# Plain float32 blocks in tiles 0 and 1 of a two-layer interaction kernel, with new orders of the work around them

**Profiler page.** One profiled execution on the slowest core, in us unless ns is written; L12 is line 12 of the kernel. 1 busy time (PEld: TensorE's weight loads), 2 busy tenths in 40 slices (PEclk: granted clock), 3 DMA queues, 4 the chain that ended last, 5 costly groups with the idle time before them and its releaser, 6 DMA issues.

```text
span 283.8 us, 3052 instructions; the slowest of 8 cores (278.5 to 283.8 us)
## 1 busy us (share of the span) xinstructions
PE 260.4 (92%) x922; PEld 173.8 (61%) x922; DVE 234.2 (83%) x171; ACT 210.4 (74%) x230; POOL 243.4 (86%) x85
## 2 busy tenths in 40 slices
PE   0199898959999999999999999999999999999994
PEld 0043265545676758585858585767677676758673
DVE  0354999739997999989797999989779999894962
ACT  3054997748887889696969796969788887879530
POOL 4757589998899999999999999898989898989900
PEclk9999999998999999999999999999999999999999
DMA  5699799999698839695979397959777595000000
GB/s 128 107 226 236 143 204 251 222 227 223 173 225 200 207 77 226 163 218 141 225 156 210 69 211 172 218 135 219 159 186 147 124 212 145 0 0 2 1 0 0
DMA packets 22422, 43.94 MB, mean 155 GB/s; under 512 B 13667, under 2 KB 14453, under 8 KB 18566
## 3 DMA queue, kind: packets, MB, share of 16 engines
q1 hardware_dynamic: 20166, 41.14, 64.8%
q10 hardware_dynamic: 1216, 1.56, 2.8%
q0 software_dynamic: 1024, 1.05, 1.8%
HBM read 40.32 MB, written 2.10 MB: 149 GB/s over the span
## 4 chain that ended last, share of the span: by engine, by line
POOL 60%; issue 23%; PE 10%; DMA 3%; DVE 2%; ACT 1%; POOLq 0%; DVEq 0%
POOL zl L317 53%; POOL rows L308 6%; PE y L811 3%; PE y L874 2%; DMA rows<-in_table,table_rows 1%; PE y L880 1%; DMA zp<-rows 1%; DVE z L628 1%; POOL w1l L331 1%; PE other L952 1%; DMA id_base<-in_ids 1%; PE topA L790 1%; PE other L790 1%; POOL za L325 0%; PE y L790 0%
## 5 line engine op out<-in xcount | busy, mean ns | idle before, releaser
L317 POOL TENSOR_TENSOR zl<-z,zh 128x2048 fp32r<-128x2048 f32 x45 | 205.9, 4604 | 10.4 <-ACT zh L505 9.8
L685 DVE TENSOR_TENSOR z<-topA,xrot 128x2048 f32<-128x2048 f32 x48 | 109.2, 2275 | 0.0
L505 ACT ACTIVATE zh<-z 128x2048 fp32r<-128x2048 f32 x48 | 91.0, 1909 | 7.2 <-DVE z L685 7.2
L874 PE MATMUL y<-zh,w1h 128*128 128x512 f32 x192 | 76.2, 397 | 5.8 <-ACT zh L505 5.8
L488 ACT ACTIVATE topA<-y,cols 32x512 f32<-32x512 f32 (+1 forms) x96 | 62.2, 648 | 21.9 <-PE y L830 16.9
L874 PE MATMUL y<-zh,w1l 128*128 128x512 f32 x192 | 75.7, 394 | 0.0
L811 PE MATMUL y<-z,w 128*128 128x512 f32 x128 | 61.3, 623 | 0.2 <-DVE z L628 0.2
L880 PE MATMUL y<-zl,w1h 128*128 128x512 f32 x192 | 57.5, 422 | 0.2 <-POOL zl L317 0.2
L874 PEld LDWEIGHTS y<-zh,w1h 128*128 128x128 f32 x192 | 36.6, 191 | 15.2 <-ACT zh L505 5.3
L880 PEld LDWEIGHTS y<-zl,w1h 128*128 128x128 f32 x192 | 35.9, 188 | 14.5 <-issue 6.7
L874 PEld LDWEIGHTS y<-zh,w1l 128*128 128x128 f32 x192 | 36.7, 191 | 7.8
(11 more groups left out here) (63 smaller groups left out, 164.2 us busy)
## 6 DMA issues: line engine op xcount, KB each, us to landing
xrot<-x_rows SPq DMA_DIRECT2D x120, 256.0 KB, 6.0
xoth<-x_rows SPq DMA_DIRECT2D x56, 64.0 KB, 5.9
x_rows<-rows SPq DMA_DIRECT2D x31, 64.0 KB, 7.4
zps<-zqh SPq DMA_DIRECT2D x12, 64.0 KB, 5.4
z<-in_w ACTq DMA_DIRECT2D x1, 640.0 KB, 6.2
rows<-in_table,table_rows POOLq DMA_INDIRECT x32, 6.7
z<-in_w SPq DMA_DIRECT2D x1, 512.0 KB, 10.7
xlow<-x_rows SPq DMA_DIRECT2D x8, 64.0 KB, 6.7
```

Source lines behind the costliest of these rows:

```text
L317: nc.gpsimd.tensor_tensor(zl[:, i, :, :], z[:, i, :, :], zh[:, i, :, :].bitcast(F32), ALU.subtract).then_inc(z_low[i], 1)
L505: nc.scalar.activation(zh[:, i, :, :], z[:, i, :, :], ACT.Copy).then_inc(z_high[i], 1)
L685: nc.vector.tensor_tensor(z[:, i, :, :], hidden, x, ALU.mult).then_inc(z_made[i], 1)
L874: mm = nc.tensor.matmul(y1[:, t % 2, :], w[:, PAIR + UNIT * i + j, :], zh[:, i, j, :], start=False, stop=False)
```

**Starting point.**

| what | value |
|---|---|
| time, median of 3 (lowest to highest) | 287.54 us (286.81 to 287.67) |
| the profiled execution's own time | 285.65 us |
| its span on the slowest core (core 6) | 283.8 us, granted clock 0.994 |
| spans of the eight cores | 278.5 to 283.8 us |
| TensorE busy | 260.4 us (92%) |
| GpSimd busy | 243.4 us (86%) |
| VectorE busy | 234.2 us (83%) |
| ScalarE busy | 210.4 us (74%) |
| chain that ended last | GpSimd 60%, issue 23%, TensorE 10% |
| one layer-1 product block (VectorE, 128x2048) | 2275 ns, x48 |
| its rounding (ScalarE) | 1909 ns, x48 |
| its low part (GpSimd) | 4604 ns, x45 |

**Task.**

```python
def _cin(x, weights, biases):          # x: B, 32, 64
    hidden = x
    for i, (w, b) in enumerate(zip(weights, biases)):
        z = jnp.einsum('bhd,bfd->bhfd', hidden, x).reshape(B, hidden.shape[1] * F, D)
        y = jnp.einsum('bcd,oc->bod', z, w) + b[None, :, None]
        y = jax.nn.relu(y)
        if i != n_layers - 1:
            hidden, direct = (y[:, :size // 2, :], y[:, size // 2:, :])   # size 128
        else:
            direct = y
        finals.append(direct)
    return jnp.concatenate(finals, axis=1).sum(-1)

e = jnp.stack([tbl_0[ids[:, 0]], ..., tbl_31[ids[:, 31]]], axis=1)
h = jnp.concatenate([_cin(e, [w0, w1], [b0, b1]), dense_ctx], axis=1)
h = jnp.maximum(h @ W_top1 + b_top1, 0.0)
h = jnp.maximum(h @ W_top2 + b_top2, 0.0)
y = h @ W_top3
```

**Change tried.** In tiles 0 and 1 the first split block is no longer split: `layer1_raw` multiplies its products in float32 with float32 weights `w1r`, which lie in a part of the gathered rows' buffer that is filled only in tile 2 (the gathers there wait for `raw_done`). Its high and low weights are made later, in tile 0's list of work. In tile 0 VectorE takes the low part of block 1 behind the short one, where before it took that of block 0 (GpSimd then made block 1's); GpSimd has one low part in tile 0 and two in tile 1. The lists of all five engines are written out anew for tiles 0 and 1, and loads, gathers and the first set of layer-0 pairs move with them. From tile 2 on the lists are nearly as before.

```diff
@@ -39,6 +39,9 @@
 SPLIT = ((0, UNIT), (1, 0), (1, UNIT))
 NSPLIT = len(SPLIT)
 HALVED = PAIR + NSPLIT * UNIT
+RAW_TILES = 2
+SPLIT_AT = (PAIR + 2 * UNIT, PAIR, PAIR + UNIT)
+FIRST_RAW = 12
 
 
 LEFT0_STEP = 4
@@ -56,8 +59,8 @@
 SET_AT = (1, 3, 7, 11)
 PAIR_ROWS = HALF * PAIR_TILES
 STACK = 3 * PAIR_ROWS
-EARLY_GATHERS = 21
-LATE_GATHERS = (2, 2, 1, 1, 1, 1, 1, 1, 1)
+EARLY_GATHERS = 20
+LATE_GATHERS = (2, 2, 1, 1, 1, 1, 1, 1, 1, 1)
 FIRST_LOW_WEIGHTS_AT = 12
 SECOND_LOW_WEIGHTS_AT = 17
 WRITES_AT = {6: 0, 7: 0, 8: 1, 9: 1, 10: 2, 11: 3, 12: 4, 13: 5, 14: 8, 15: 9}
@@ -129,13 +132,15 @@
 
         flat = z[:, :, :, :].rearrange("p i j n -> p i (j n)")
         w0_ab = flat[:, 1, 0:2 * FIRST_KINDS * OUT].rearrange("p (e k o) -> p e k o", e=2, k=FIRST_KINDS)
-        w1s = flat[:, 2, 0:HALVED * OUT].rearrange("p (j o) -> p j o", j=HALVED)
+        w1s = flat[:, 2, 0:SPLIT_AT[0] * OUT].rearrange("p (j o) -> p j o", j=SPLIT_AT[0])
         w0_st = hA[:, :, :].rearrange("p m s -> p (m s)").rearrange("p (e k o) -> p e k o", e=2, k=PAIR_TILES)
 
 
         flat_rows = rows[:, :, :, :].rearrange("p t g d -> p (t g d)")
         wA = flat_rows[:, 0:2 * H1].rearrange("p (k n) -> p k n", k=2)
         wB = flat_rows[:, 2 * H1:2 * H1 + M1 * H2].rearrange("p (m n) -> p m n", m=M1)
+
+        w1r = flat_rows[:, FIRST_RAW * GATHERS * DIM:FIRST_RAW * GATHERS * DIM + UNIT * OUT].rearrange("p (j o) -> p j o", j=UNIT)
 
         xin = [zp[0:FIELDS, t, :] for t in range(SPREAD)]
         select_in = z0[0:2 * FIELDS, UNIT - 1, 0:SELECT]
...
@@ -243,6 +250,14 @@
 
             return bass.AP(x_dram.tensor, x_dram.offset + (t * X_ROWS + row) * N, [list(d) for d in dims])
 
+        def split_before(i, t):
+
+            return max(t - RAW_TILES, 0) if i == 0 else t
+
+        def weights_of(i):
+
+            return slice(SPLIT_AT[i], SPLIT_AT[i] + UNIT)
+
         def set_pairs_before(k):
 
             return sum(len(s) for s in SETS[:k])
...
@@ -325,33 +340,41 @@
                 nc.gpsimd.tensor_tensor(za[mine, 1, :], xlow[mine, :], xhigh[mine, :],
                                         ALU.mult).then_inc(alone_late_made, 1)
 
-            def low_weights(units):
-
-                pool.wait_ge(w1_high, 1 if units.start == 0 else 2)
-                nc.gpsimd.tensor_tensor(w1l[:, units, :], w1s[:, units, :], w1h[:, units, :].bitcast(F32),
+            def low_weights(units, source, nth):
+
+                pool.wait_ge(w1_high, nth)
+                nc.gpsimd.tensor_tensor(w1l[:, units, :], source, w1h[:, units, :].bitcast(F32),
                                         ALU.subtract).then_inc(w1_low, 1)
 
             for n in range(EARLY_GATHERS):
                 if n == FIRST_LOW_WEIGHTS_AT:
-                    low_weights(slice(0, PAIR + UNIT))
+                    low_weights(slice(0, PAIR + UNIT), w1s[:, 0:PAIR + UNIT, :], 1)
                 if n == SECOND_LOW_WEIGHTS_AT:
-                    low_weights(slice(PAIR + UNIT, HALVED))
+                    low_weights(weights_of(2), w1s[:, weights_of(2), :], 2)
                 gather(n)
             for t in range(TILES):
                 late = EARLY_GATHERS + sum(LATE_GATHERS[:t])
                 late = range(late, late + sum(LATE_GATHERS[t:t + 1]))
-                if t:
+                if t == 0:
+                    low1(2, t)
+                    low_weights(weights_of(0), w1r, 3)
+                    products_alone_late()
+                    for n in late:
+                        gather(n)
+                elif t < RAW_TILES:
+                    low1(1, t)
+                    for n in late:
+                        gather(n)
+                    low1(2, t)
+                else:
                     low1(0, t)
-                for n in late[0:1]:
-                    gather(n)
-                if t < LAST:
-                    low1(1, t)
-                for n in late[1:2]:
-                    gather(n)
-                if t == 0:
-                    products_alone_late()
-                if t < LAST:
-                    low1(2, t)
+                    if t == RAW_TILES:
+                        pool.wait_ge(raw_done, RAW_TILES)
+                    for n in late:
+                        gather(n)
+                    if t < LAST:
+                        low1(1, t)
+                        low1(2, t)
 
         @block.sync
         def _(sp):
@@ -388,35 +411,42 @@
                 write_x(sp, 1, copy)
             sp.wait_ge(x_written[0], 32)
             load_x(sp, 0, [1])
-            sp.dma_start(w1s[:, PAIR + UNIT:, :], w1_blocks[:, 2 * PAIR + UNIT:, :]).then_inc(w1_in[1], 16)
-            sp.wait_ge(x_written[1], 32)
-            load_x(sp, 1, [1])
+            sp.dma_start(w1s[:, PAIR + UNIT:, :], w1_blocks[:, 2 * PAIR + UNIT:2 * PAIR + 2 * UNIT, :]).then_inc(w1_in[1], 16)
+            sp.dma_start(w1r, w1_blocks[:, 2 * PAIR + 2 * UNIT:, :]).then_inc(w1r_in, 16)
             for t in range(2, 4):
                 sp.wait_ge(gathered[t], 16 * GATHERS)
                 for copy in range(2):
                     write_x(sp, t, copy)
+            sp.wait_ge(x_written[1], 32)
+            load_x(sp, 1, [1])
             sp.wait_ge(x_written[2], 32)
             sp.wait_ge(z0_made, 2)
             sp.wait_ge(alone_made, 1)
             load_other(sp, 2)
             load_x(sp, 2, [0])
+            sp.wait_ge(x_written[3], 32)
             load_alone(sp, 2)
-            sp.wait_ge(x_written[3], 32)
             load_alone(sp, 3)
+            sp.wait_ge(z0_made, 4)
+            sp.wait_ge(alone_made, 2)
+            load_other(sp, 3)
+            sp.wait_ge(plain_made, 1)
+            sp.wait_ge(short_made, 1)
+            sp.wait_ge(z_made[1], 1)
+            load_x(sp, 3, [0])
             load_x(sp, 2, [1])
             for t in range(4, EARLY_WRITES):
                 sp.wait_ge(gathered[t], 16 * GATHERS)
                 for copy in range(2):
                     write_x(sp, t, copy)
+            sp.wait_ge(z_made[0], 1)
+            sp.wait_ge(z_made[2], 1)
+            load_x(sp, 3, [1])
             for t in range(TILES):
                 u = t + X_SLOTS
-                if u < TILES:
+                if 0 < t and u < TILES:
                     sp.wait_ge(x_written[u], 32)
-                    if u - OTHER_SLOTS < SPREAD:
-                        sp.wait_ge(z0_made, 2 * (u - OTHER_SLOTS + 1))
-                        sp.wait_ge(alone_made, u - OTHER_SLOTS + 1)
-                    else:
-                        sp.wait_ge(other_ready, u - OTHER_SLOTS - SPREAD + 1)
+                    sp.wait_ge(other_ready, u - OTHER_SLOTS - SPREAD + 1)
                     load_other(sp, u)
                     sp.wait_ge(plain_made, t + 1)
                     sp.wait_ge(short_made, t + 1)
...
@@ -500,8 +530,8 @@
             def round1(i, t):
 
                 act.wait_ge(z_made[i], t + 1)
-                at_least(act, high_done[i], t)
-                at_least(act, z_low[i], t)
+                at_least(act, high_done[i], split_before(i, t))
+                at_least(act, z_low[i], split_before(i, t))
                 nc.scalar.activation(zh[:, i, :, :], z[:, i, :, :], ACT.Copy).then_inc(z_high[i], 1)
 
             def round_short(t):
@@ -543,10 +573,10 @@
                 rows_of = slice(0, PAIR_ROWS * len(SETS[k]))
                 nc.scalar.activation(zqh[rows_of, :], zq[rows_of, :], ACT.Copy).then_inc(set_high, 1)
 
-            def round_weights(units):
-
-                act.wait_ge(w1_in[0 if units.start == 0 else 1], 16)
-                nc.scalar.activation(w1h[:, units, :], w1s[:, units, :], ACT.Copy).then_inc(w1_high, 1)
+            def round_weights(units, source, loaded):
+
+                act.wait_ge(loaded, 16)
+                nc.scalar.activation(w1h[:, units, :], source, ACT.Copy).then_inc(w1_high, 1)
 
             act.dma_start(select_in, selection).then_inc(select_loaded, 16)
             act.dma_start(w0_ab, w0_pairs).then_inc(w0_in, 16)
...
@@ -574,21 +604,36 @@
             act.wait_ge(cols_in, 16)
             hidden_out(0, 0)
             keep_rights(1, 1)
-            round_weights(slice(PAIR + UNIT, HALVED))
+            round_weights(weights_of(2), w1s[:, weights_of(2), :], w1_in[1])
             hidden_out(0, 1)
-            for t in range(TILES):
+            round_short(0)
+            hidden_out(1, 0)
+            round1(1, 0)
+            round1(2, 0)
+            for t in range(SPREAD):
+                direct_out(t)
+            hidden_out(1, 1)
+            place_other(2)
+            round_weights(weights_of(0), w1r, w1r_in)
+            round_short(1)
+            round1(1, 1)
+            place_other(3)
+            round1(2, 1)
+            hidden_out(2, 0)
+            direct_out(2)
+            place_set(0)
+            hidden_out(2, 1)
+            round_set(0)
+            last_out(0)
+            for t in range(RAW_TILES, TILES):
                 round1(0, t)
-                if SPREAD <= t + 2 < TILES:
```

(125 more changed lines are left out.)

**After the run.** The edit saved 1.5% of the run time.

The changed kernel takes 281.8 us (median of 10 runs, 280.1 to 283.9) against 287.0 us of the kernel before, run beside it (10 runs); the ratio is 0.9851 with a 95% interval of 0.9803 to 0.9900, that is 4.3 us less (2.9 to 5.7). The ratio sets the mean of the fast runs of each kernel side by side (282.1 and 286.4 us) and leaves out one slow run of the kernel before (307.1 us), so it gives less than the 5.2 us between the medians. The profiled execution took 281.2 us, with a span of 279.4 us on its slowest core, now core 1.

What follows compares the result with a forecast made beforehand. The prediction took TensorE to bound the kernel: tile 2's first split block starting near 69.3 us instead of 74.7, perhaps 0.6 us given back, everything behind unchanged, about -4.8 us in sum. It forecast 282.8 us, range 281.0 to 285.3.

Steps and rivals of the forecast that it cites:

- TensorE sets the pace, and what GpSimd saves is worth nothing by itself: Steady part, 150 to 260 us: TensorE busy for all 110 us, so time can only come from its holes in tiles 0 to 2.
- 5.8 us of waits and 1.6 us of a lowered clock can be had: Tiles 0 to 2: three TensorE waits for ScalarE's rounded high parts, plus slow matmuls behind the longest; about 7.4 us reachable.
- The float32 blocks cost TensorE 1.4 us: Tiles 0 and 1: each plain float32 block takes 3.4 us against 2.7 us for three split passes; twice, 1.4 us added.
- Two waits of TensorE stay: New orders: about 1.7 us after 45 us for tile 1's first product, about 2 us near 61 us for tile 2's hidden rows.
- Tile 2's first split block starts 5.4 us earlier: End of the changed stretch: this block was to start near 69.3 us instead of 74.7; everything behind stays.
- The 0.6 us set aside for a clock drop or late operands: Perhaps 0.6 us was to come back as a clock drop after the second wait or late operands in tile 2.

**Why the prediction was right, and where its steps missed.**

The main cause: in tiles 0 and 1 TensorE, which sets the pace, stood waiting for ScalarE's roundings, 4.9 to 6.9 us on each core, and in the changed kernel none of these waits is left. The largest part of the gain comes from one place in ScalarE's list, where a copy that waits for a load stood ahead of tile 1's last rounding. Moving that copy and what hangs on it (the first set of layer-0 pairs) behind the rounding, and nothing else, made the kernel before 1.0% faster, 3.0 us, where the whole change gives 4.3 us; put back in the changed kernel, it lengthened tiles 0 and 1 from 34.9 to 36.7 us. The float32 blocks with the old lists gave a ratio of 1.0017 (0.9971 to 1.0064). Not every wait came from a load: some 3.0 us, for two roundings of tile 0, stayed when this copy and a second load-bound one were moved and all blocks kept split, and went only with the whole change. On core 6 of the kernel before:

```profile
53.93 2.28 DVE L685 TENSOR_TENSOR z<-topA,xrot 128x2048 f32<-128x2048 f32 x1
...
60.50 0.59 ACT L534 ACTIVATE topA<-xlow 32x512 f32<-32x512 f32 x1 [3.88 <-DMA xhigh<-x_rows]
61.03 1.89 ACT L505 ACTIVATE zh<-z 128x2048 fp32r<-128x2048 f32 x1
...
62.98 0.80 PE L874 MATMUL y<-zh,w1h 128*128 128x512 f32 x1 [2.88 <-ACT zh L505]
```

The product that the rounding reads is made by 56.2 us. The copy waits 3.88 us for its load, the rounding comes behind it at 61.03 us, and TensorE waits 2.88 us for that. The Trainium skill, "TensorE: Matmul & The Clock Gate" (its table of specs), gives ScalarE, VectorE and GpSimd strictly first-in-first-out queues. By that, the rounding can't pass the copy however early its input is ready, and the trace agrees: it starts 4.8 us after its input was made. Where the copy was moved, the same rounding ran right behind the one before it, and the TensorE wait was gone.

Step by step:

- *TensorE sets the pace, and what GpSimd saves is worth nothing by itself.* Right. With GpSimd's low parts halved from tile 1 on, some 95 us of its work, the ratio was 0.9991 (0.9957 to 1.0025). The part of the span behind tile 2's plain block is 211.9 us before and after, though GpSimd's 60% of the chain of waits pointed at it.
- *5.8 us of waits and 1.6 us of a lowered clock can be had.* Right for the one core that was read, and narrow. It named these waits and not what opened the longest, ScalarE's copy behind a load. From tile 0's to tile 2's plain block the eight cores took 37.5 to 41.0 us, and four of them waited 0.5 to 2.2 us more for the rounding of the short units, behind a second load-bound copy of ScalarE; the prediction saw neither. The clock did stay up: no core falls below 1.00 between 30 and 80 us in the changed kernel, where five did. At the lower level, 1.2 GHz, the matmuls of 512 columns were 0.43 us apart, at 2.4 GHz 0.23 us. The Trainium skill, "TensorE: Matmul & The Clock Gate" (section "Back-to-back issue gap"), gives a gap of N/1.2 ns at the lower clock, by which an estimate for N = 512 is 427 ns: the trace agrees.
- *The float32 blocks cost TensorE 1.4 us.* Right in size. One of them holds TensorE from 44.24 to 47.78 us on core 2, 3.5 us, against 2.7 us for three split passes: 0.8 us each, 1.6 us for the two.
- *Two waits of TensorE stay: 1.7 us for tile 1's first product, and about 2 us ahead of layer 0 of tile 3, for tile 2's hidden rows.* This is the step that missed. Both are there, the second for the reason given, but together they are 1.7 us (0.7 and 1.0 us) on every core, and the first lies mostly ahead of tile 1's plain block, for tile 1's hidden rows. TensorE had more to do meanwhile than the schedule behind the forecast held: in tiles 2 and 3 layer 0 ends with a float32 matmul of 16 rows that the schedule left out. On core 1 of the changed kernel:

```profile
53.75 1.12 PE L879 MATMUL y<-za,w 16*128 16x512 f32 x2
...
66.52 1.12 PE L879 MATMUL y<-za,w 16*128 16x512 f32 x2
```

  The next matmul starts 1.05 us behind each of them, 2.1 us for the two, and the waits had been forecast 2.0 us too long: what was put down as waiting was work. That these two errors cancel is luck. The forecast's own terms show that something was missing: 5.8 and 1.6 us gained, less 1.4 us of dearer matmuls and 3.7 us of waits that stay, leave 2.3 us, and not the 5.4 us of the next step.
- *Tile 2's first split block starts 5.4 us earlier.* It starts 37.7 us behind tile 0's plain block (core 1), against 42.5 us before (core 6): 4.7 us. Over the eight cores the stretch between the plain blocks shrinks by 4.3 us in the mean. The 0.6 us set aside for a clock drop or late operands wasn't needed; by luck it covered part of this. 4.8 us were forecast and 4.3 us measured: the mechanism was right, the closeness of the sum partly luck.

What each part of the change is worth: the place of the set's copy 3.0 us alone (1.8 to 4.1), and less, 1.8 us of the stretch, when it is put back in the changed kernel; float32 blocks nothing alone. With the set's place and a second copy's moved and all blocks split, the kernel is 0.9% faster, tiles 0 and 1 take 35.8 us on four cores and up to 39.1 us on the others. With everything they take 34.9 to 35.0 us on all eight. One reason can be read there: with split blocks TensorE still waits 3.0 us for two roundings of tile 0, 1.4 us of it for the first, which a float32 block doesn't need. How the remaining gain divides between the blocks and the other moves was not isolated. The low part given to VectorE in tile 0 looks like no help: with it back on GpSimd, tiles 0 and 1 took 33.5 us on three of the four cores that were read, 1.4 us less, and 34.9 us as before on the fourth. The time (0.9833, 0.9714 to 0.9952, against 0.9851) doesn't resolve that.

**What to carry to other kernels.**

Where an engine works through a fixed list, look first at what in it waits for a load, and put that behind whatever the bounding engine wants next; relief of the same engine was worth nothing here while it stood there. A share of the chain of waits is not a price: an engine with 60% of it, just fast enough, had its work halved for no gain at all. Read the stretch that a change touches on all cores, not on the slowest alone, and lay out the bounding engine's small instructions too before calling a gap a wait.

**What the runs showed that was not expected.**

The rest of the span, from tile 2's plain block on, is 211.8 to 212.0 us on all cores of all kernels that have full low parts, whatever happened before it; only with GpSimd's low parts halved is it 211.4 to 211.5 us. So the cores of a run differ only by what comes before that block, in the first 75 us; in the changed kernel tile 0's plain block starts between 28.3 and 32.6 us, and that is nearly all of the spread. Why it starts so differently was not followed. On core 6 of the kernel before, the set's load took from 50.7 us (issue) to 60.5 us until ScalarE could go on, some 10 us, with the DMA engines busy from 50 to 60 us (share 1.05), while the loads of this group landed in 6.6 us in the median.

A wait of TensorE did not always cost the clock. In the kernel before, matmuls of 512 columns were 0.43 us apart soon after a wait of 1.9 us on core 4 and of 1.8 us on core 5, while on core 1 the granted clock stayed at 1.00 behind a wait of 2.3 us.
